# The tail of a graph layer set beside its last group of windows, with its loads and stores reordered and filler products added

**Profile.** How to read it: one execution, slowest core, us unless ns; L and a number is a source line. 1 busy time by engine, 2 the same in 40 slices (tenths; PEclk the granted TensorE clock), 3 DMA queues, 4 the chain that set the end, 5 groups by cost and what they waited for, 6 DMA issues and landing times.

```text
span 1332.9 us, 24339 instructions
## 1 busy us (share of the span) xinstructions
PE 1202.5 (90%) x7150; PEld 910.9 (68%) x7151; DVE 682.5 (51%) x2053; ACT 608.0 (46%) x1564; POOL 559.8 (42%) x538
## 2 busy tenths in 40 slices
PE   8999989788998999999999985526999999999996
PEld 5544444356666677777777654525999999999995
DVE  5822041268788788888888776841222222222121
ACT  2333323246666566656666565632334333333431
POOL 0000002777777777777777700770212122121221
PEclk9999999879999899999999886557999999999998
DMA  6324354455555555455455403395566565665652
GB/s 246 163 98 164 119 218 154 114 137 135 143 137 135 138 134 142 135 135 136 133 140 135 131 15 127 116 364 200 169 188 186 170 197 168 189 185 171 197 168 47
DMA packets 76643, 205.88 MB, mean 154 GB/s; under 512 B 15614, under 2 KB 42614, under 8 KB 64912
## 3 DMA queue, kind: packets, MB, share of 16 engines
q1 hardware_dynamic: 45744, 134.52, 29.2%
q0 software_dynamic: 30816, 70.31, 21.6%
HBM read 158.59 MB, written 46.19 MB: 154 GB/s over the span
## 4 chain that ended last, share of the span: by engine, by line
PE 61%; DVE 11%; ACT 3%; issue 2%; DMA 1%; SPq 1%; DVEq 0%; POOL 0%; ACTq 0%; POOLq 0%
PE psum L1439 59%; DVE arena L879 2%; DVE arena L890 1%; PE psum L1707 1%; DVE arena L869 1%; SPq L522 1%; ACT arena L1379 1%; DMA expert_rows<-arena 1%; DVE arena L1033 1%; ACT arena L1308 1%; DVE arena L1024 1%; DVE arena L1021 1%; PE psum L1659 1%; DVE arena L872 0%; DMA arena<-expert_rows 0%
## 5 line engine op out<-in xcount | busy, mean ns | idle before, releaser
L1439 PE MATMUL psum<-arena 128*128 (+8 forms) x6579 | 1138.9, 319 | 66.3 <-DVE arena L890 30.0
L1439 PEld LDWEIGHTS psum<-arena 128*128 128x128 f32 (+4 forms) x6579 | 847.8, 174 | 322.7 <-issue 191.1
L573 POOL DMA_INDIRECT arena<-node_rows,idx_i x416 | 413.2, 993 | 138.3 <-issue 126.1
L593 POOL DMA_INDIRECT out<-arena x56 | 86.5, 1545 | 340.0 <-DVE arena L1226 276.5
L1424 ACT ACTIVATE arena<-psum,arena 128x128 f32<-128x128 f32 x448 | 126.6, 372 | 196.1 <-PE psum L1439 195.9
L1223 DVE TENSOR_TENSOR arena<-psum,arena 128x256 f32<-128x256 f32 x56 | 23.8, 424 | 276.1 <-PE psum L1439 276.1
L1308 ACT COPY arena<-psum 128x792 f32 x104 | 85.2, 819 | 144.7 <-PE psum L1439 144.6
L879 DVE TENSOR_TENSOR arena<-arena 128x256 f32<-128x256 f32 x416 | 147.9, 416 | 2.0 <-ACT arena L1371 2.0
L1302 ACT ACTIVATE arena<-iota_r,ndl 128x128 f32<-128x128 f32 x416 | 132.3, 394 | 0.8 <-issue 0.8
L1267 ACT COPY arena<-psum 128x512 f32<-128x512 f32 x100 | 58.4, 588 | 118.0 <-PE psum L1439 118.0
L561 POOL MEMSET arena<- 128x7392 f32 x1 | 6.3, 6258 | 207.7 <-PE psum L1447 207.7
(11 more groups left out here) (240 smaller groups left out, 681.1 us busy)
## 6 DMA issues: line engine op xcount, KB each, us to landing
arena<-in_w SPq DMA_DIRECT2D x64, 1024.0 KB, 5.2
node_rows<-arena SPq DMA_DIRECT2D x24, 1056.0 KB, 3.9
arena<-local_destinations SPq DMA_DIRECT2D x52, 256.0 KB, 3.4
arena<-expert_rows SPq DMA_DIRECT2D x56, 134.0 KB, 2.1
arena<-node_rows,idx_i POOLq DMA_INDIRECT x416
arena<-item_runs SPq DMA_DIRECT2D x26, 128.0 KB
out<-arena SPq DMA_DIRECT2D x1, 3072.0 KB
arena<-in_x SPq DMA_DIRECT2D x4, 640.0 KB, 15.2
```

The costliest lines, as they stand in the source:

```text
L573: g.indirect_dma_start(out=ring[:, place(n, k), :], out_offset=None, in_=h_tab, in_offset=bass.IndirectOffsetOnAxis(ap=idx_i[:, i:i + 1], ...
L593: g.indirect_dma_start(out=out, out_offset=bass.IndirectOffsetOnAxis(ap=tok_u[:, par:par + 1], axis=0), in_=y_out[:, par], in_offset=None, ...
L1439: return t_.matmul(o, lhsT, rhs, start=first, stop=last, **kw)
```

**Old kernel.**

- time, median of 3 runs: 1329.91 us (1329.86 to 1330.26)
- time of the profiled execution: 1334.63 us
- its span in the profile: 1332.9 us
- TensorE busy: 1202.5 us (90%)
- VectorE busy: 682.5 us (51%)
- ScalarE busy: 608.0 us (46%)
- GpSimd busy: 559.8 us (42%)
- granted TensorE clock, mean: 0.93

**Computes.**

```python
def reference(x, src, dst, edge_type_8, ...):
    xn = _layernorm(x)
    x = x + _L0_gnn_ref(xn, W, attn_src, attn_dst, edge_index, edge_type_8) \
          + _L0_mix_ref(xn[None], Wq, Wkv, Wproj, bproj)[0]
    x = x + _L0_ffn_ref(_layernorm(x)[None], Wr, br, ln_g, ln_b, W1, b1, W2, b2)[0]
    return x

def _L0_gnn_ref(...):          # per edge: softmax over the edges of one destination
    h_all = einsum('nf,rof->rno', x, W).reshape(r, n, h, d)
    scores = leaky(<h_all[type, src], attn_src> + <h_all[type, dst], attn_dst>)
    w = exp(scores - amax[dst]); w = w / segment_sum(w, dst)[dst]
    return segment_sum(h_all[type, src] * w, dst).reshape(n, h * d)

def _L0_ffn_ref(x, ...):       # 8 experts, hidden width 1024, the best 2 of each row
    probs = softmax(xt @ Wr + br); top_p, top_idx = top_k(probs, 2)
    xe = layernorm(xt) * ln_g[e] + ln_b[e]
    y = gelu(xe @ W1[e] + b1[e]) @ W2[e] + b2[e]
    return sum over the chosen two of (top_p / top_p.sum()) * y
```

**Change tried.** The last group (n = NG - 1) is taken out of the loop on VectorE, ScalarE and TensorE and written out. Its windows 1 and 3 use PSUM banks 4 to 7, the others banks 0 to 3, and TensorE waits only for the window before the last one to be taken. On VectorE the last group's adds are interleaved with `combine(0)` and `spreads(0)`, whose scratch is moved into the first part of the ring. On SyncE all eight second expert matrices (1 MB each) are loaded before the output's first store, which is now five stores, each as soon as its chunk is combined; the first four first expert matrices are loaded ahead of the waits for `sent` and `out_init`, and these waits are outside the loop. TensorE runs three filler products after each mix beat from beat 53 on, and 28 before the first expert tile, behind a signal that GpSimd gives three tiles before its last scatter. ScalarE gets two one-element activations (Sqrt, Gelu) with no use of their result. Left out of the diff, at "...": the new semaphore's name, a moved buffer, loop bounds as shown elsewhere, and two further calls of `stay_warm`.

```diff
--- before.py
+++ after.py
@@ -154,10 +154,12 @@
         buf = Region(C0, 49164)
         s_parts = buf(NT, 3, R * H, dt=BF16)
         temps_from = buf.lo
+        oh = buf(3, 4, P)
+        fac = buf(2, H)
+        assert buf.lo <= 39168
         rmask = buf(IT, R, dt=BF16)
         dl_b = buf(2, G // 2, P, dt=BF16)
         ohT = buf(2, G // 2, P, dt=BF16)
-        oh = buf(3, 4, P)
         tmp_s = buf(G // 2 * H, R)
         s_dst = buf(2, G, H)
         sc = buf(P)
...
@@ -254,8 +255,10 @@
         b1_rows = at(0, P)[0:X * FC]
         b1_cols = at(P, X * FC)
         b2_all = at(2 * P, X, D)
-        Z1 = Z0 + 26 * XW + 1792
-        late = Region(Z1, 50368)
+
+        assert (NG - 2) % RING == 0 and Z0 == 39168
+        late = Region(RG, ACC)
+        scrap = late(1)
         inv = late(NT * H)
         pr = inv.rearrange("p (t x) -> p t x", x=X)
         top = late(CH, 2, CH, X)
...
@@ -381,7 +384,14 @@
 
 
         BANK = (0, 1, 2, 3, 6)
+        OUT_READY = NT // CH + 3 + X
         EARLY = 7
+        LAST_BEAT = 2 * NT + 3
+        assert EARLY + 2 * NG >= LAST_BEAT
+
+        def bank_set(n, w):
+
+            return 4 * (w % 2) if n == NG - 1 else 0
 
         def beats(n):
 
@@ -501,15 +511,15 @@
                 sp.wait_ge(rows_in[n % RING], 16 * G * (n // RING + 1))
             sp.wait_ge(sum_added, 4 * NG)
             sp.wait_ge(slots_copied, 4 * NG)
-            for e in range(4):
+            for e in range(X):
                 load_w2(e)
-            sp.wait_ge(x1_ready, 1)
-            sp.dma_start(out[0:(NT - 1) * P, :].rearrange("(j p) d -> p j d", p=P), x_sb[:, 0:NT - 1, :]).then_inc(out_init, 16)
+            for c in range(NT // CH):
+                lo, hi = c * CH, min((c + 1) * CH, NT - 1)
+                sp.wait_ge(x1_ready, c + 1)
+                sp.dma_start(out[lo * P:hi * P, :].rearrange("(j p) d -> p j d", p=P), x_sb[:, lo:hi, :]).then_inc(out_init, 16)
             sp.dma_start(out[(NT - 1) * P:N, :], x_sb[0:LASTN, NT - 1, :]).then_inc(out_init, 16)
-            for e in range(4, X):
-                load_w2(e)
-
-            sp.wait_ge(out_init, 32)
+
+            sp.wait_ge(out_init, 16 * (NT // CH + 1))
             sp.wait_ge(rows_normed, NT)
             sp.dma_start(b1_rows, b1.rearrange("e (c p) -> (e c) p", p=P)).then_inc(b1_in, 16)
             sp.dma_start(b2_all.rearrange("p e d -> p (e d)"),
@@ -521,17 +531,30 @@
             for e in range(X):
                 sp.dma_start(x_rows[bass.ds(ends[e], P), :], xs_pad).then_inc(out_init, 16)
 
+            def load_rows(n, row):
+                sp.dma_start(xg[:, n], x_rows[bass.ds(row, P), :]).then_inc(xg_in[n], 16)
+
+            def load_w1(n, expert):
+                sp.dma_start(w1_now[:, n].rearrange("p c f -> p (c f)"),
+                             w1[bass.ds(expert, 1)].rearrange("e p f -> p (e f)")).then_inc(w1_in[n], 16)
+
             sp.wait_ge(tiles_ready, 1)
-            with sp.Fori(0, FT // 4) as turn:
-                r_regs = load_values(ENG.SP, ftab[0:1, bass.ds(4 * turn + FT, 4)], X * XR)
-                experts = load_values(ENG.SP, ftab[0:1, bass.ds(4 * turn, 4)], X - 1)
-                sp.wait_ge(sent, 16 * 2 * NT)
-                sp.wait_ge(out_init, 16 * (4 + X))
+            experts = load_values(ENG.SP, ftab[0:1, 0:4], X - 1)
+            for n in range(4):
+                load_w1(n, experts[n])
+            r_regs = load_values(ENG.SP, ftab[0:1, FT:FT + 4], X * XR)
+            sp.wait_ge(sent, 16 * 2 * NT)
+            sp.wait_ge(out_init, 16 * OUT_READY)
+            for n in range(4):
+                load_rows(n, r_regs[n])
+            with sp.Fori(0, FT // 4 - 1) as turn:
+                r_regs = load_values(ENG.SP, ftab[0:1, bass.ds(4 * turn + FT + 4, 4)], X * XR)
+                experts = load_values(ENG.SP, ftab[0:1, bass.ds(4 * turn + 4, 4)], X - 1)
                 for n in range(4):
-                    sp.wait_ge(tile_done, 4 * turn + n + 1)
-                    sp.dma_start(xg[:, n], x_rows[bass.ds(r_regs[n], P), :]).then_inc(xg_in[n], 16)
-                    sp.dma_start(w1_now[:, n].rearrange("p c f -> p (c f)"),
-                                 w1[bass.ds(experts[n], 1)].rearrange("e p f -> p (e f)")).then_inc(w1_in[n], 16)
+                    sp.wait_ge(tile_done, 4 * turn + n + 5)
+                    load_rows(n, r_regs[n])
+                    load_w1(n, experts[n])
+
         @block.gpsimd
         def _(pool):
             step = Chain(pool, pool_step)
@@ -579,11 +602,13 @@
                 pool.wait_ge(routed, c + 1)
                 for j in range(CH * c, CH * c + CH):
                     pool.wait_ge(rows_normed, j + 1)
+                    if j == NT - 3:
+                        pool.sem_inc(nearly_sent, 1)
                     n = P if j < NT - 1 else LASTN
                     for w in range(2):
                         g.indirect_dma_start(out=x_rows, out_offset=bass.IndirectOffsetOnAxis(ap=slot_u[0:n, w, j:j + 1], axis=0),
                                              in_=xs[0:n, j, :], in_offset=None).then_inc(sent, 16)
-            pool.wait_ge(out_init, 16 * (4 + X))
+            pool.wait_ge(out_init, 16 * OUT_READY)
 
 
             with pool.Fori(0, FT // 2) as turn:
@@ -881,13 +906,14 @@
 
             def add_slot(n, w, b):
                 a = tile_of(acc, b)
+                slot = bank_set(n, w)
                 dve.wait_ge(sum_made, 4 * n + w + 1)
                 if n or w:
                     dve.wait_ge(slots_copied, 4 * n + w)
                     dve.wait_ge(sum_added, 4 * n + w)
                 if w == 0:
                     step.settle()
-                v.scalar_tensor_tensor(out=a, in0=a, scalar=goes_on[:, 4 * n + w:4 * n + w + 1], in1=psum[:, 0, 0:HW],
+                v.scalar_tensor_tensor(out=a, in0=a, scalar=goes_on[:, 4 * n + w:4 * n + w + 1], in1=psum[:, slot, 0:HW],
                                        op0=ALU.mult, op1=ALU.add).then_inc(sum_added, 1)
 
             def rescale(n, b):
...
@@ -1002,10 +1028,7 @@
                     weigh(n + 1, 0)
                 if here:
                     b_last = b[3]
-            add_slot(NG - 1, 3, b_last)
-            dve.wait_ge(sum_added, 4 * NG)
-            dve.wait_ge(slots_copied, 4 * NG)
-            dve.wait_ge(mix_added, NT)
+            last_blocks = load_values(ENG.DVE, b0_tab[:, 4 * (NG - 1):4 * NG], NT - 1)
 
 
             cells = acc[:, 0:NT].rearrange("p j (h d) -> p (j h) d", h=H)
@@ -1023,8 +1046,7 @@
                 to = x_sb[:, c * CH:(c + 1) * CH, :].rearrange("p j (h d) -> p (j h) d", h=H)
                 step(v.tensor_tensor(to, to, part, ALU.add))
                 step.settle()
-                if c == NT // CH - 1:
-                    dve.sem_inc(x1_ready, 1)
+                dve.sem_inc(x1_ready, 1)
 
             def spreads(c):
 
@@ -1130,13 +1152,27 @@
                 step.settle()
                 dve.sem_inc(routed, 1)
 
+
+            assert 4 * 4 * (NG - 1) - (TE - 1) >= 2 * CH
+            n = NG - 1
+            add_slot(n - 1, 3, b_last)
+            rescale(n, last_blocks[0])
+            weigh(n, 1)
+            weigh(n, 2)
+            add_slot(n, 0, last_blocks[0])
+            weigh(n, 3)
+            add_slot(n, 1, last_blocks[1])
+            dve.wait_ge(slots_copied, 4 * n)
+            dve.wait_ge(mix_added, NT)
             combine(0)
+            add_slot(n, 2, last_blocks[2])
             spreads(0)
             step(v.tensor_scalar(order, iota_r[:, 0:X], -1.0, float(X), ALU.mult, ALU.add))
             step(v.tensor_scalar(offset, iota_r[:, 0:X], float(XR), None, ALU.mult))
             step(v.tensor_scalar(here_rows[:, 0:1], pcol[:, 0:1], float(LASTN), None, ALU.is_lt))
             step(v.memset(keep[:, :, 0], 0.0))
             step(v.memset(keep[:, :, 1:], 1.0))
+            add_slot(n, 3, last_blocks[3])
             scales(0)
             step(v.tensor_scalar(upper, iota_r[:], pcol[:, 0:1], None, ALU.is_gt))
             step(v.tensor_scalar(xs[:, :, D + X], iota_r[:, 0:NT], float(P), pcol[:, 0:1], ALU.mult, ALU.add))
@@ -1145,6 +1181,9 @@
             step.settle()
             step(v.tensor_scalar(xs_pad[:, D + X:D + X + 1], pcol[:, 0:1], float(N), None, ALU.add))
             for c in range(NT // CH):
+                if c == 1:
+                    dve.wait_ge(sum_added, 4 * NG)
+                    dve.wait_ge(slots_copied, 4 * NG)
                 if c + 1 < NT // CH:
                     combine(c + 1)
                     spreads(c + 1)
@@ -1305,7 +1344,10 @@
 
             def copy_slots(n, w, b):
                 act.wait_ge(sum_made, 4 * n + w + 1)
-                a_.copy(acc[:, 1:, :][:, bass.ds(b, 3), :], psum[:, 1:4, 0:HW]).then_inc(slots_copied, 1)
+                slot = bank_set(n, w)
+                if n == NG - 1:
+                    act.wait_ge(slots_copied, 4 * n + w)
+                a_.copy(acc[:, 1:, :][:, bass.ds(b, 3), :], psum[:, slot + 1:slot + 4, 0:HW]).then_inc(slots_copied, 1)
 
```

(63 more changed lines are left out.)

**Effect.** Faster: a run takes 0.69% less time than it did.

| | before | changed |
|---|---|---|
| time, median of 10 executions each | 1329.88 us (1326.69 to 1332.5) | 1319.3 us (1318.08 to 1326.0) |
| ratio, 95% interval | | 0.9931 (0.9914 to 0.9947) |
| span in the profile | 1332.9 us | 1317.3 us |
| TensorE busy | 1202.5 us | 1212.6 us |
| granted TensorE clock, mean | 0.93 | 0.941 |

The kernel became faster by 10.6 us of the medians, or 9.2 us by the ratio. The spans differ by 15.6 us, since the profiled execution of before took 1334.63 us, 4.8 us above its median, while that of the changed kernel, 1319.12 us, was typical. So the spans are read here stretch by stretch and the gain by the times. A granted clock is the mean over its stretch, as a part of full speed.

A forecast was written before the change was run, and what follows sets the result against it. A chain over VectorE, GpSimd, SyncE and TensorE was taken to set the end, everything before the first expert tile counting in full. Savings of 6.5 + 5 + 4 + 2 = 17.5 us gave 1312 us, range 1304 to 1320.

The forecast's parts named there:

- The routing chain moves forward by 6.5 us: Last windows to first expert tile: chunk 0 no longer waits for windows 2 and 3, so routing starts about 6.5 us earlier.
- Late weights and the output store leave the stretch before the tiles: Last scatter's end to row loads: without 4 MB of late expert weights and the 3 MB output store, 5 us saved.
- The estimate of 3 us for an unloaded stretch: Last scatter's end to 906.98 us: 7.9 us before, estimated at 3 us without the load on the DMA engines.
- Rows no longer load beside the first weights: Row loads before the first tiles: the second row tile no longer shares the DMA with first weights, about 4 us saved.
- the two terms on loads: Before the tiles: 5 us from late weights and output store moved away, about 4 us from rows loading without first weights.
- Fillers ahead of the tiles save 2 us: Start of the expert tiles: filler products give full clock from the first product, granted 0.50 to 0.67 before; about 2 us.
- Fillers in the last groups, taken as neutral: Last groups of windows: the filler products there were expected to neither gain nor lose time.
- The way to the other side: Expert tiles, 418 us: fillers use up clock, 5% lower there costs 21 us, giving 1333 us; chance of slower 0.02.

**Why the prediction was wrong: the loads did not pay, the split did.**

Predicted were 1312 us, 17.5 us below the kernel before; the changed kernel took 1319.3 us, 10.6 below. **The main cause of the gain is the split of the last group**: with the last group's adds set between the steps of the first routing chunk, but neither the new order of loads and stores nor the fillers, the kernel took 1322.89 us (7.0 us below the kernel before), and with only this split taken out of the changed kernel it took 1326.45 us (7.3 us above the changed kernel on the same chip). **The main cause of the shortfall is the 4 MB of first expert matrices, loaded ahead of the waits for the scatters.** They kept the DMA engines full while the last scatters landed: with one matrix ahead in place of four the kernel took 1315.37 us, ratio 0.9884 against 0.9931, intervals apart.

The stretches of the profiles, in us, each from the start or end that the trace gives. The rescaling is VectorE's first operation of the last group on the accumulator, `combine` the first operation of routing. "Split undone" is the changed kernel without the split, "split alone" the kernel before with it, and "one matrix ahead" the changed kernel with one first expert matrix ahead of the waits:

| stretch | before | changed | split undone | split alone | one matrix ahead |
|---|---|---|---|---|---|
| last gather's end to last group's rescaling | 26.7 | 17.4 | 24.3 | 21.6 | 20.9 |
| rescaling to first `combine` | 15.5 | 5.2 | 13.6 | 5.2 | 5.2 |
| first `combine` to last scatter's end | 87.8 | 90.0 | 88.8 | 90.1 | 90.1 |
| last scatter's end to row loads | 7.9 | 9.5 | 9.3 | 8.1 | 5.0 |
| row loads to first tile's products | 6.9 | 4.5 | 4.5 | 6.3 | 4.4 |
| from there to the end | 419.0 | 419.7 | 419.3 | 420.1 | 419.9 |

Point by point:

- **The routing chain moves forward by 6.5 us: right in kind, near in size.** Against the kernel with the split undone the first `combine` follows the rescaling 8.4 us sooner (5.2 for 13.6), and 1.2 us come back because two adds now stand inside the chain: 7.2 us, and 7.3 us in the time. With one set of PSUM banks in place of two the stretch took 8.2 us; 1.7 of these 3 us are the next window's later start, the rest slower products at a lower clock, and the times do not resolve it. Against the kernel before another 1.0 us is lost on the way to the last scatter (87.8 to 88.8), and not by the split: in every other profile, the one with the split undone too, a chunk of routing takes 13.3 to 13.5 us where it took 13.1. About 0.12 us of that stand at the signal that VectorE now gives per chunk (for the output's five stores); the rest was not examined.
- **Late weights and the output store leave the stretch before the tiles, 5 us saved between the last scatter and the row loads: wrong, the step that failed.** It took 9.5 us in place of 7.9. The prediction counted what leaves the stretch and not what the same change puts there: four matrices of 1 MB, issued at 876.2 us, seven microseconds before GpSimd is done. The stretch 880 to 890 us shows a DMA share of 1.00 at 393 GB/s, and the last six scatters needed a median of 7.6 us to land. With 1 MB ahead they needed 5.0, and the stretch fell to 5.0 us.

  The estimate of 3 us for an unloaded stretch was too low as well: in that run the DMA share was 0.18 or less from 884 us on, and the last scatter, issued at 883.26 us, landed only after 6.4 us. So even the best run got 2.9 of the 5 us. And the 7.9 us of before did not end with a scatter: SyncE's eight padding stores, whose issuing took 11.19 us (3.97 in the changed kernel), ended at 906.68 us, while the last scatters took at most 8.4 us and so had landed by 905.9. In the changed kernel the last of these stores was issued at 875.0 us, 8.6 us ahead of the scatters' end in place of 2.1; the four matrices took their place.

  The Trainium skill ("DMA: Bandwidth & Descriptors", "Issuing engines are not separate DMA queues") says that transfers started by different engines run on the same 16 DMA engines and interleave; by that rule a load from SyncE's queue delays scatters from GpSimd's, and the two landing times, 7.6 and 5.0 us, agree.
- **Rows no longer load beside the first weights, 4 us saved: right in kind, 2.4 us in size** (6.9 to 4.5). The term counted the landing of the second tile's rows, and that did come about 4 us sooner. But the first tile's rows took 2.1 us to land, as before, and what stands behind them now shows: the second transpose, which waits for VectorE's copy of the first and had been covered by the later rows. Together the two terms on loads were to bring 9 us and brought 0.8 in the profiles (14.8 to 14.0). With the order of loads and stores put back the kernel took 1320.97 us, ratio 0.9922 against the changed kernel's 0.9931, intervals overlapping: nothing that can be measured.
- **Fillers ahead of the tiles save 2 us: wrong.** 28 products took 9.33 us and raised the granted clock to 1.00, but ended at 884.63 us, and TensorE had nothing to do until 895.31. The clock was back at 0.50 when the tiles began, and the first 32 products took 5.68 us, against 5.04 before. The size was right: with 80 products in place of 28 the same 32 took 3.73 us, and the tiles as a whole about 2 us less in the profile, although the time did not resolve it (1318.96 us against 1319.13). The Trainium skill ("TensorE: Matmul & The Clock Gate", "Part 1: The HAM clock gate") says that the throttled state is the default and that activity releases it; these rows agree (0.50 before the fillers, 1.00 at their end, 0.50 again at the tiles), and a filler block that ends too early gained nothing. The wait that it was to cover had not shrunk but grown.
- **Fillers in the last groups, taken as neutral: open.** The stretch from the last gather to the last group's rescaling was 17.4 to 24.3 us in seven profiles with them and 21.6 to 26.7 us in three without. It differs by up to 7 us between kernels that are the same up to there, and the granted clock dips at other places each time (750 to 760 us: 0.75 in one profile of the changed kernel, 1.00 in the other, 0.64 before); that the dips make the difference is likely but not shown. What the fillers do to the clock is clear: 0.93 to 0.97 from 750 to 800 us in the seven, 0.80 to 0.87 in the three. What that is worth is not: without them the kernel took 1323.51 us, but by the ratios it lay only 0.0006 above the changed kernel. Anything from 0 to 4 us fits. Between the profiles of the kernel before and the changed one this stretch alone differs by 9.3 us, so their spans differ by more than the times.
- **The way to the other side**, a lower clock in the tiles paid for the fillers, did not occur: 419.0 us of tiles before, 419.7 after, with the granted clock at 1.00 from 910 to 1290 us.

The account of the medians: 7.3 us from the split and about nothing from the loads' new order. The rest of the 10.6 us, some 3 us, is there: without the split the changed kernel is still 0.0021 below the kernel before (interval 0.9967 to 0.9991). By exclusion it belongs to the fillers of the last groups, but that is argued and not shown: taking them out did not clearly cost 3 us, and the early one-element Sqrt and Gelu were not run alone.

**What to carry to other kernels.**

A prefetch moved ahead of a wait was not free here, since what the wait was for used the same DMA engines: move ahead only the transfer that is needed first (1 MB here; none ahead was not run), and leave the others behind the wait. Count for a stretch what a change puts into it as well as what it takes out. Filler products must last until the work arrives, so their number follows from the wait's length: 28 ended 10.7 us too early and gained nothing, 80 ended about as the rows came.

**What the hardware showed beyond that.**

- After the last filler the granted clock was still 1.00 from 886 to 888 us, without a product, then 0.51 from 888 to 890 us, and 0.50 when the tiles began. TensorE's rows of the changed kernel (PE busy, clock, DMA share, GB/s):

```profile
884.00:886.00 2.00, 0.63 (x6) 1.00 1.02 416
886.00:888.00 2.00, 0.00 (x0) 1.00 1.03 399
888.00:890.00 2.00, 0.00 (x0) 0.51 1.01 386
```

- The clock also dips where TensorE is busy. In the kernel before, 750 to 760 us, TensorE was busy 9.21 of 10 us and the granted clock was 0.64; where such dips fall differs from run to run. What sets them off is not settled by these runs.
- From the first `combine` to the last scatter's end all eight profiles with the split show 90.0 to 90.2 us, with all 8 MB of second matrices loaded at its start as well as with the later 4 MB beside its end: this chain of VectorE, ScalarE and GpSimd kept its pace under either load.
- Small scatters did not land at once on nearly free DMA engines: with one matrix ahead, the last scatter (53 rows) took 6.4 us from issue to landing, with a DMA share of 0.18 or less in the last 5 us of it.
